# Moving projections, the probabilities-times-v product and early casts to other steps of a fused attention and binary-feed-forward kernel

**Profile.** How to read it: one execution, slowest core, us unless ns; L and a number is a source line. 1 busy time by engine, 2 the same in 40 slices (tenths; PEclk the granted TensorE clock), 3 DMA queues, 4 the chain that set the end, 5 groups by cost and what they waited for, 6 DMA issues and landing times.

```text
span 1525.7 us, 32210 instructions; the slowest of 8 cores (1516.0 to 1525.7 us)
## 1 busy us (share of the span) xinstructions
PE 1491.5 (98%) x11538; PEld 1056.4 (69%) x11538; DVE 924.1 (61%) x2006; ACT 528.9 (35%) x1008; POOL 115.8 (8%) x188
## 2 busy tenths in 40 slices
PE   7999999999998999998999999999999999999998
PEld 3346888884445778787467777778747777778853
DVE  4779676755588566664357656565445755566434
ACT  4345657434233333331134333333104423333211
POOL 1000101011231000000010000000011000000000
PEclk9899999999999999999999999999999999999999
DMA  8973977895857687698476768769748578878742
GB/s 283 286 223 114 247 182 222 189 219 185 210 170 180 159 181 184 157 223 197 153 187 201 179 148 200 177 154 231 201 159 222 172 182 156 186 164 183 196 124 97
DMA packets 183930, 285.44 MB, mean 187 GB/s; under 512 B 121440, under 2 KB 121568, under 8 KB 182752
## 3 DMA queue, kind: packets, MB, share of 16 engines
q1 hardware_dynamic: 162560, 203.68, 50.2%
q0 software_dynamic: 21216, 79.70, 22.8%
HBM read 246.65 MB, written 37.75 MB: 186 GB/s over the span
## 4 chain that ended last, share of the span: by engine, by line
PE 91%; DVE 3%; DMA 2%; issue 2%; ACT 1%; DVEq 0%; POOL 0%; SPq 0%; ACTq 0%; POOLq 0%
PE ps L913 50%; PE ps L961 13%; PE ps L807 7%; PE ps L784 6%; PE ps L748 6%; PE ps L982 4%; PE ps L819 3%; PE ps L836 2%; PE ps L856 2%; DMA ringP<-wp 1%; DMA xn<-xr 1%; DVE tbuf L1412 0%; DMA xb<-x 0%; DVE tbuf L1410 0%; DVE h L1439 0%
## 5 line engine op out<-in xcount | busy, mean ns | idle before, releaser
L913 PE MATMUL ps<-h,ringF 128*128 128x256 f16 x6400 | 722.7, 274 | 4.1 <-DVE ringF L1328 3.9
L913 PEld LDWEIGHTS ps<-h,ringF 128*128 128x128 fp8e4 x6400 | 623.0, 98 | 101.5 <-issue 16.1
L1109 ACT ACTIVATE P<-T,mng 128x384 f16<-128x384 f32 (+2 forms) x256 | 149.5, 585 | 158.4 <-DVE mng L1522 142.2
L961 PE MATMUL ps<-ringF,h 128*128 128x512 fp8e4 x800 | 178.2, 379 | 0.0
L1522 DVE CUSTOM_DVE_ANT_0 T<-ps,mask 128x384 f32<-128x384 f32 (+2 forms) x256 | 124.6, 527 | 36.7 <-PE ps L836 36.7
L961 PEld LDWEIGHTS ps<-ringF,h 128*128 128x128 f16 x800 | 78.3, 98 | 93.7
L748 PE MATMUL ps<-xn,ringF 128*128 128x512 f16 x512 | 114.7, 382 | 1.4 <-ACT xn L1054 1.4
L1500 DVE TENSOR_TENSOR s<-s,ps 128x512 f32<-128x512 f32 x56 | 38.2, 686 | 122.7 <-PE ps L913 83.4
L807 PE MATMUL ps<-xn,ringP 128*128 128x512 f16 x384 | 93.1, 386 | 6.2 <-DVE qT L1400 3.7
L748 PEld LDWEIGHTS ps<-xn,ringF 128*128 128x128 fp8e4 x512 | 50.4, 99 | 62.8 <-issue 3.5
L1504 DVE TENSOR_TENSOR s<-s,ps 128x512 f32<-128x512 f32 x56 | 38.4, 686 | 91.2 <-PE ps L913 66.4
(11 more groups left out here) (138 smaller groups left out, 1531.1 us busy)
## 6 DMA issues: line engine op xcount, KB each, us to landing
ringF<-k SPq DMA_DIRECT2D x130, 512.0 KB, 5.1
ringF<-w1s SPq DMA_DIRECT2D x96, 512.0 KB, 4.7
ringP<-wp POOLq DMA_DIRECT2D x56, 512.0 KB, 10.0
ringF<-w0s SPq DMA_DIRECT2D x24, 512.0 KB, 6.3
ringF<-w2s SPq DMA_DIRECT2D x24, 512.0 KB, 4.3
stage<-wp POOLq DMA_DIRECT2D x8, 1024.0 KB, 10.3
w1s<-ringF POOLq DMA_DIRECT2D x16, 512.0 KB, 4.7
ob<-x POOLq DMA_DIRECT2D x32, 256.0 KB, 6.3
```

Source lines behind the costliest of these rows:

```text
L913: ins = e.matmul(ps[bk][:, fc * 256:fc * 256 + 256], w[:, col:col + 128], a[:, kc * 256:kc * 256 + 256], start=fresh and fc == 0 and kc == ...
L961: ins = e.matmul(ps[bk][:], a[:, kc * 256 + c * 128:kc * 256 + c * 128 + 128], w[:, kc % 8 * 512:kc % 8 * 512 + 512], start=fresh and kc = ...
L1109: e.activation(dst, src, AF.Exp, bias=mng[:, col:col + 1], scale=-1.0, accum_out=sums[:, col:col + 1]).then_inc(a_exp, 1)
```

**Timings so far.**

| what | value |
|---|---|
| profiled execution, its own time | 1527.22 us |
| its span, slowest core (5) | 1525.7 us (cores 1516.0 to 1525.7) |
| TensorE busy | 1491.5 us, 98% |
| VectorE / ScalarE / GpSimd busy | 924.1 / 528.9 / 115.8 us |
| mean granted TensorE clock, core 5 | 0.992 |
| TensorE busy from 0 to 38 us | 28.91 us |
| TensorE busy from 110 to 138 us | 24.57 of 28.00 us |
| TensorE busy from 840 to 860 us (block 2, layer 2 starts), clock | 18.11 of 20.00 us, 0.91 |
| TensorE busy from 1500 to 1526 us | 19.98 us |
| data moved | 285.44 MB, mean 187 GB/s |

**Computes.**

```python
xn = layernorm(x)                              # x: [8, 2048, 1024]
q, k, v = split(xn @ in_proj_w.T)              # 16 heads of 64; rotary step on q and k
scores = q @ k.T / 8, masked to the 250 latest keys
s = (softmax(scores) @ v) @ out_proj_w.T
sign = lambda kb: where(kb, 1.0, -1.0)         # k0: [2048, 4096], k1: [4096, 4096], k2: [4096, 1024]
h = relu(s0 * concat([xn, -xn]) @ sign(k0)) * 2
h = relu(s1 * h @ sign(k1)) * 2
out = x + s * silu(s2 * h @ sign(k2))
```

**Change tried.** In layer 2 the product with v (`attend`) moves from steps 10, 16, ... to steps 9, 15, ..., directly behind the scores of a later chunk. The q and k projections of blocks 1 to 3 in layer 2 move from steps 0, 2, 6, 8, ... to steps 1, 3, 5, 7, 11, 13, ... In blocks 2 and 3 the first product of layer 2 is issued ahead of the first scores. In block 0 four v units move from layer 1 into steps 5, 8, 11 and 14 of layer 2, with weights in their own buffers; the other v weights are staged as f32 and cast by ScalarE, as the q and k weights are; v units begin three rounds later, and the casts stand behind other units. The last rotary step of block 0 moves into layer 2, and the last difference sums of block 1 are split over steps 0, 1 and 3. Slots of the layer norm move. At the start ScalarE runs one extra Ln, one burst of six warming matmuls is gone, and VectorE normalizes tile 0 ahead of the statistics of tile 1.

```diff
-LN_SLOT = {0: [5, 19, 33, 47], 1: [36, 41, 46, 51], 2: [36, 41, 46, 51], 3: []}
+LN_SLOT = {0: [12, 24, 36, 47], 1: [35, 40, 44, 49], 2: [35, 40, 44, 49], 3: []}
-ROUNDS0 = ([["f"] * 4, ["f"] * 4 + ["q", "k"]] + [["f", "f", "q", "f", "f", "k", "v"]] * 6 + [["q", "v", "v", "k"]])
+ROUNDS0 = [r.split() for r in ("f f f f", "f f f f q k", "f f q f f k", "f f q f f k", "f f q f f k",
+                               "f f q f f k v", "f f q f f k v", "f f q f f k v", "q v k")]
-CASTS = {1: [0, 1], 2: [2], 3: [3], 4: [4], 5: [5, 6], 6: [7]}
-FIRST_IN_B = {0: 8, 1: 1, 2: 1, 3: 1}
+STAGED = [("qk", 0), ("qk", 1), ("qk", 2), ("qk", 3), ("qk", 4), ("v", 0), ("v", 1), ("qk", 5), ("qk", 6), ("qk", 7)]
+CASTS = {(1, 3): 0, (2, 1): 1, (2, 4): 2, (3, 3): 3, (4, 3): 4, (5, 1): 5, (5, 3): 6, (5, 4): 7, (6, 3): 8, (7, 3): 9}
...
 def qk_in_b(b, t):
-    c, r = divmod(t, 6)
-    if r in (0, 2) and FIRST_IN_B[b] <= c + 1 < 8:
+    if b and t in (1, 3):
+        return 1, t // 2
+    c, r = divmod(t + 1, 6)
+    if b and r in (0, 2) and 1 <= c < 7:
         return c + 1, r // 2
     return None
...
@@ GpSimd, weights of block 0 @@
-                if b == 0 and kind == "qk":
-                    if j >= 2:
-                        e.wait_ge(a_cast, j - 1)
-                    e.dma_start(stage[j % 2][:], src).then_inc(s_stage[j % 2], 16)
+                if b == 0:
+                    n = STAGED.index((kind, j))
+                    if n >= 2:
+                        e.wait_ge(a_cast, n - 1)
+                    e.dma_start(stage[n % 2][:], src).then_inc(s_stage[n % 2], 16)
                     return
...
+            e.wait_ge(p_qk, 16)
+            e.dma_start(wv0[0][:], dwp.ap()[wp_row("v", 2)]).then_inc(s_wv0, 16)
+            for i in range(2):
+                e.dma_start(wv0[1 + i][:], dwp.ap()[wp_row("v", 3)][:, i * 1024:(i + 1) * 1024]).then_inc(s_wv0, 16)
...
@@ TensorE @@
             for t in range(4):
                 ln_transposes(t)
-                if t < 3:
+                if t < 2:
                     warm(6)
...
                 for t in range(56):
                     g, pos = divmod(t, 7)
+                    if b in SEVEN and t == 0:
+                        product(b, 0, 1)
                     if t % 3 == 0 and t // 3 < 16:
                         scores(b, t // 3)
-                    if t % 6 == 4 and t >= 10:
-                        attend(b, (t - 10) // 6)
+                    if t % 6 == 3 and t >= 9:
+                        attend(b, (t - 9) // 6)
                     if qk_in_b(b, t):
                         qk_unit(b, *qk_in_b(b, t), 7)
-                    if b and t in V_IN_B:
+                    if t in V_IN_B:
                         v_unit(b, V_IN_B[t], 5)
-                    product(b, g, F1_ORDER[pos])
+                    if t or b not in SEVEN:
+                        product(b, g, F1_ORDER[pos])
...
@@ ScalarE @@
             e.wait_ge(g_set, 3)
+            e.activation(rec[:, 0:1], eps[:], AF.Ln)
             ln_inv(0)
             ln_inv(1)
             ln_evict(0)
             ln_inv(2)
+            ln_evict(1)
             ln_inv(3)
-            for t in range(1, 4):
-                ln_evict(t)
+            ln_evict(2)
+            ln_evict(3)
...
-                                if b == 0 and u == 4:
-                                    for j in CASTS.get(g, []):
-                                        cast(j)
+                                if b == 0 and (g, u) in CASTS:
+                                    cast(CASTS[g, u])
...
@@ VectorE @@
-                        e.wait_ge(a_cast, 8)
+                        e.wait_ge(a_cast, len(STAGED))
...
-            for t in range(4):
+            ln_stat(0, xb0[0], s_x0[0], 16)
+            ln_norm(0, xb0[0])
+            ln_stat(1, xb0[1], s_x0[1], 16)
+            for t in (2, 3):
                 ln_stat(t, xb0[t], s_x0[t], 16)
-                if t:
-                    ln_norm(t - 1, xb0[t - 1])
+                ln_norm(t - 1, xb0[t - 1])
...
-                        if b and g:
+                        if b and 1 <= g < 8:
                             d_sums(g - 1)
                         for kind in kinds:
                             if kind in ("q", "k"):
-                                rope(b, qn // 2, qn % 2, unit_bank(b, n, None, qn))
+                                if b or qn < 15:
+                                    rope(b, qn // 2, qn % 2, unit_bank(b, n, None, qn))
...
+                    if b == 0 and t == 1:
+                        rope(0, 7, 1, unit_bank(0, None, None, 15))
+                    if b == 1 and t in (0, 1, 3):
+                        d_sums(7, [t - t // 3])
```

More of the change, by code:

```diff
@@ L60, in unit_bank @@
         return 5 + vn % 2
-    return 7 if qn == 15 else 3 + qn % 2
+    return {14: 2, 15: 7}.get(qn, 3 + qn % 2)
 def qk_in_b(b, t):
-    c, r = divmod(t, 6)
-    if r in (0, 2) and FIRST_IN_B[b] <= c + 1 < 8:
+    if b and t in (1, 3):
+        return 1, t // 2
+    c, r = divmod(t + 1, 6)
+    if b and r in (0, 2) and 1 <= c < 7:
         return c + 1, r // 2
@@ L125, in build_nc @@
     xr0 = at("xr0", [128, 1024], F16, s1[0], 0)
+    wv0 = [at(f"wv0_{i}", [128, n], BF16, h2, off) for i, (n, off) in enumerate([(2048, 12288), (1024, 6144), (1024, 22528)])]
     first = [at(f"first{i}", [128, 4096], U8, h2, off) for i, off in enumerate([18432, 26624, 2048])]
@@ L156, in build_nc @@
     s_stage = [sem(f"dma_stage{i}") for i in range(2)]
+    s_wv0 = sem("dma_v_weights_second_half")
     s_dst = [sem(f"dma_D_store{i}") for i in range(4)]
@@ L320, in build_nc @@
     for b in range(NB):
-        order = [("v", j) for j in range(4)]
+        order = []
         if b:
-            order += [("qk", j) for j in range(8)]
+            order = [("v", j) for j in range(4)] + [("qk", j) for j in range(8)]
         for kind, j in order + [("wo", j) for j in range(4)]:
@@ L619, in _ @@
             e.wait_ge(v_xn, 4)
-            load_p(0, "qk", 0)
+            load_p(0, *STAGED[0])
             e.wait_ge(v_d0, 1)
[L622 to L632, removed]
+            for kind, j in STAGED[1:]:
+                load_p(0, kind, j)
+            e.wait_ge(p_qk, 16)
+            e.dma_start(wv0[0][:], dwp.ap()[wp_row("v", 2)]).then_inc(s_wv0, 16)
+            for i in range(2):
+                e.dma_start(wv0[1 + i][:], dwp.ap()[wp_row("v", 3)][:, i * 1024:(i + 1) * 1024]).then_inc(s_wv0, 16)
             load_x(4)
@@ L795, in wait_p @@
             def wait_p(b, kind, j):
-                if b == 0 and kind == "qk":
-                    e.wait_ge(a_cast, j + 1)
+                if b == 0 and kind != "wo":
+                    e.wait_ge(a_cast, STAGED.index((kind, j)) + 1)
                 else:
@@ L814, in v_unit @@
                 wait_bank(bk)
-                wait_p(b, "v", 2 * half)
-                wait_p(b, "v", 2 * half + 1)
-                for kc in range(8):
-                    w = ringP[wp_tile(b, "v", 2 * half + kc // 4)][:].bitcast(BF16)
-                    ins = e.matmul(ps[bk][:], xn[:, kc * 512 + tt * 128:kc * 512 + tt * 128 + 128],
-                                   w[:, kc % 4 * 512:kc % 4 * 512 + 512], start=kc == 0, stop=kc == 7)
+                if b == 0 and half:
+                    e.wait_ge(s_wv0, 16 * 3)
+                else:
+                    wait_p(b, "v", 2 * half)
+                    wait_p(b, "v", 2 * half + 1)
+                for kc in range(8):
+                    if b == 0 and half:
+                        w = wv0[0][:, kc * 512:kc * 512 + 512] if kc < 4 else \
+                            wv0[1 + (kc - 4) // 2][:, kc % 2 * 512:kc % 2 * 512 + 512]
+                    else:
+                        w = ringP[wp_tile(b, "v", 2 * half + kc // 4)][:].bitcast(BF16)
+                        w = w[:, kc % 4 * 512:kc % 4 * 512 + 512]
+                    ins = e.matmul(ps[bk][:], xn[:, kc * 512 + tt * 128:kc * 512 + tt * 128 + 128], w,
+                                   start=kc == 0, stop=kc == 7)
                 ins.then_inc(p_v, 1)
@@ L1054, in ln_evict, with cast @@
                 e.copy(dst, src).then_inc(a_xT, 1)
-            def cast(j):
-                e.wait_ge(s_stage[j % 2], 16 * (j // 2 + 1))
-                if j >= 4:
+            def cast(n):
+                kind, j = STAGED[n]
+                e.wait_ge(s_stage[n % 2], 16 * (n // 2 + 1))
+                if kind == "qk" and j >= 4:
                     e.wait_ge(p_qk, 2 * (j - 4) + 2)
-                e.copy(wqk0[j % 4][:], stage[j % 2][:]).then_inc(a_cast, 1)
+                dst = wqk0[j % 4][:] if kind == "qk" else ringP[j][:].bitcast(BF16)
+                e.copy(dst, stage[n % 2][:]).then_inc(a_cast, 1)
             def v_evict(b, g, bk):
@@ L1214, in _ @@
                     t_cast(0, 4, 0)
+                    t_cast(0, 4, 1)
                 for t in range(57):
@@ L1221, in _ @@
                         exps(b, s, r)
-                    if t % 6 == 4 and t >= 10:
-                        av_evict(b, (t - 10) // 6)
```

(24 more changed lines are left out.)

**Predicted.** The prediction took TensorE, busy 98% of the span, as the bound, so only idle time and half-clock stretches could be won. Gains of 20 us less 2 us for v units left 18 us: 1508 us expected, between 1500 and 1521.

**Outcome.** About level: a run takes 0.41% more time than it did.

The changed kernel is slower. The ratio of its time to that of the kernel before is 1.0041, 95% interval [1.0023, 1.006]: about 6 us of 1528.

What follows compares the result with a forecast made beforehand.

Steps and rivals of the forecast that it cites:

- the strongest way to no gain: Layer 2: probabilities' transposes land after the earlier attend, 1 us wait in each of 32 chunks; staged loads starve round 5; near 1540 us.
- Start, 1.5 us: Kernel start: the 1.28 us table load, a warming burst and one position in VectorE's order leave the path, 1.5 us.
- Block 0, layer 1, 7 us: First layer of block 0, 30 to 58 us: earlier cast and later v units win 5 us idle, 2 us lost clock.
- 2 us for casts that crowd ScalarE: Set against the gains: v units, whose casts now crowd ScalarE, cost 2 us.
- Block 1, 5.5 us: Block 1: difference sums split and put behind q's rotary step; k projection's 3.67 us wait and slow matmuls saved, 5.5 us.
- End of block 1, 2.5 us: Near the end of block 1: the 3.9 us wait behind a sign conversion falls with earlier layer-norm slots, 2.5 us.
- Blocks 2 and 3, 2.5 us: Blocks 2 and 3: a product now stands ahead of the first scores and projection, 2.5 us, an estimate.
- Switches, 1 us: TensorE: fewer switches between small and full matmuls, 1 us.

**Why the prediction was wrong.**

I forecast 1508 us, a gain of 18 us; the kernel lost 0.4%, about 6 us.

**The main cause.** The product of probabilities and v was moved one product earlier, directly behind the next scores. Its input comes by DMA transposes that land 6.1 us (median; up to 18.9) after they are issued, and the issue is tied to TensorE's own steps. The time between issue and use fell from 12.1 to 8.5 us in the median and from 9.5 to 6.0 us at least, and TensorE waited 2.7 to 12.5 us on every core. What shows it as the cause: with three x loads moved out of the way of weight stores in GpSimd's queue (the second cause, below) the kernel took 1.0051 of the time before with the product at its new step and 0.9957 with it at its old step, nothing else differing: 0.94%, 14 us. Without that move of the x loads, putting the product back brought only 0.3% (1.0041 to 1.0012), because the second cause then still stopped TensorE. With the product with v and the q and k projections moved and nothing else, the kernel before took 2.2% longer, and its waits behind the transposes rose from 0.1 to 22.5 us in the mean of the cores.

**The step of the prediction that failed** is the treatment of this as the unlikely other side: the sum of 18 us held nothing for the transposes. I named them as the strongest way to no gain, with 1 us of wait in each of 32 chunks, but took no margin from the trace. The profile before shows almost no wait for transposes, and that is no measure of slack: it was 3 to 6 us over a median landing, and the move took 3.6 us of it. It also isn't a wait of 1 us everywhere: 3 to 5 waits a core, of up to 9.0 us, at places that differ from core to core.

**That scatter matters because the slowest of eight cores sets the time.** The mean span of all cores hardly moved, 1520.5 us against 1520.8 to 1521.6 us in three sets of runs of the kernel before; the slowest core stood 12.8 us above the mean, where it stood 7.0 to 8.0 us above it before. Over all the kernels tried it stood 12.8 to 17.1 us above with the product at its new step and 8.8 to 12.8 us with it at the old one. My sum was made for one core.

**The second cause was missed altogether.** In block 0 the layer norm moved from step 7 to step 14. An x load in GpSimd's queue waits for it, and weight stores stand behind that load; the queue idled 35.5 us, the reloads came late, and TensorE stopped for 3.7 to 6.6 us near 203 us on all cores. I had taken the slots of block 0 for harmless. With the product with v at its old steps, moving the x loads behind the stores took the ratio from 1.0012 to 0.9957, 8 us. With the product at its new steps it gave nothing (1.0041 and 1.0051): then the transposes were waited for near 300 us instead, 1.9 to 5.0 us on seven cores. The slots could not simply go back: with the v units now in layer 2 the earlier norm made SyncE's queue wait for the last of them, and the kernel took 1.0084.

**A third loss stood in no term of the sum.** Where layer 2 of block 0 starts, near 118 us, a sign conversion on VectorE now stops TensorE for 3.7 us on every core, where two waits of 1.4 and 1.8 us stood, and the 32 matmuls behind it take 5.3 to 6.5 us instead of 3.65. That is about 2 to 3 us more a core, an estimate from these rows, and it was there in every kernel built from the changed one. The v units that were moved out of layer 1 seem to have covered VectorE's work there; this is read from the timelines, no run put one back.

**The terms of the sum, against the traces.**
- Start, 1.5 us: right. The first layer-1 matmul started at 20.4 us in the mean of the cores before and 19.0 after.
- Block 0, layer 1, 7 us, less 2 us for casts that crowd ScalarE: right in kind. The waits for q, k and v weights were 6.2 to 9.3 us on a core and are 2.0 to 4.9 us, of which 0 to 2.9 us stand behind casts between 80 and 95 us; between 30 and 58 us the clock is 1.00 instead of 0.86.
- Block 1, 5.5 us: the k projection's wait of 3.7 us is gone and the matmuls there run at full clock, but a sign conversion now makes TensorE wait 1.1 to 1.8 us, and the third part of the split sums ends so late that SyncE's queue sends six or seven weight loads in a burst ahead of the first transpose. With the product with v at its old steps that left waits of 1.9 to 8.4 us near 530 us on five of eight cores; with the sums whole those were gone, but 5.0 to 5.5 us stood near 485 us on all, and the mean of all cores was 4.2 us longer (the ratios, 1.0048 and 1.0012, have intervals that overlap). The term was a gain, smaller than I counted.
- End of block 1, 2.5 us: a mis-sized term. The 3.9 us wait was on the one core that I had read; no other core of that execution waited for a sign conversion of that layer for more than 0.4 us, and after the change three cores wait for one 1.1 to 2.5 us, some 50 us earlier.
- Blocks 2 and 3, 2.5 us: a gain, larger than I counted. In each of the two blocks two waits of 0.9 and 1.0 us are gone, and from 840 to 860 us TensorE is busy 20.0 us at clock 1.00, where it was busy 18.1 us at 0.91.
- Switches, 1 us: right in kind. A chunk of layer 2 without a wait went from 26.4 to 26.3 us; over the 24 chunks of blocks 1 to 3 that is about 2 us, an estimate from rounded figures.

So the gains were largely there and were eaten: with both causes taken away the mean of all cores fell by 9.8 us (1521.3 to 1511.5) and the slowest by 6.4 us. Even then 18 us was too much; the wait near 530 us, still 1.7 to 6.1 us on four cores, the wait near 118 us and the term taken from one core are part of the rest.

**What to carry to other kernels.**

The absence of a wait says nothing of its margin: before a consumer is moved earlier, take from the trace the time from the producer's issue to its use, and set it against the whole spread of landings, not the median. When a step moves, follow every in-order queue whose entries wait on it, and look at what stands behind them: here an x load that nobody was in a hurry for held weight stores that everybody needed. With several cores, read the waits of all of them and expect a random wait to be paid at its worst core.

**What the runs showed that I had not expected.**

- A removed wait can bring nothing while a second one is near: the four kernels with and without the two causes stand at 1.0041, 1.0051, 1.0012 and 0.9957; each alone brings 0.3% or nothing, both 0.8%.
- One DMA transpose of the same size landed after 3.6 us at least and 18.9 us at most on one core, and its issue kept SyncE's queue busy for 1.3 to 6.3 us.
- A wait costs TensorE more than its length: after 6.61 us of idle 64 matmuls took 9.17 us, where they take 7.15 us at full clock, so 2.0 us came on top. After 3.7 us of idle 32 matmuls took 5.3 to 6.5 us instead of 3.65.
